# A perceiver kernel with another beginning: x first, then the weights, then the context by quarters, and the rotary tables at the front of the key stage

## The chip, the cores and the metric

The kernel runs on one core of a Trainium2 chip. The metric is the time of one execution on the device in microseconds (us). Several executions are timed; the profile comes from one of them.

## The reference, cut to what matters

The whole computation is four layers of cross attention, self attention and feed-forward over 256 latent rows of width 256, with a context of 4096 rows. The change is in the cross attention of the first layer and in what is done ahead of it:

```python
x = x + L0_xattn(layernorm(x), ctx, Wq, Wk, Wv, Wo, q_norm_w, k_norm_w)

def L0_xattn(x, context, Wq, Wk, Wv, Wo, q_norm_w, k_norm_w):
    q = heads(x @ Wq.T)          # 16 heads of width 16
    k = heads(context @ Wk.T)
    v = heads(context @ Wv.T)
    q = rms_norm(q, q_norm_w)    # q * rsqrt(mean(q*q) + 1e-6) * w
    k = rms_norm(k, k_norm_w)
    q = apply_rope(q, q_cos, q_sin)   # concat[t1*cos - t2*sin, t2*cos + t1*sin]
    k = apply_rope(k, k_cos, k_sin)
    attn = softmax(q @ k.T * 16 ** -0.5)
    return merge(attn @ v) @ Wo.T
```

The other layers follow: `L0_attn`, `L0_ffn`, then `L1_xattn` and so on. They are computed as before; only a few waits and the order of some allocations differ in them.

## The kernel before, in words

The program is a row of blocks. In a block each of the five engines has its own instruction list, and a block ends when all engines have come to its end (the branch rows at line 105 are these ends). A value that crosses from one engine to another inside a block is guarded by a counter (`Counter`), on which the reader waits.

**The opening.** `perceiver` (line 2764 on) opens with a block in which SP issues all DMAs of the beginning in one row: x, the identity matrix, the nine DMAs of the first area, then the context. The first area holds `Wq`, `Wk`, `Wv`, `Wo` (256 KB each), the rotary tables `q_cos`, `q_sin` (8 KB each), `k_cos`, `k_sin` (128 KB each, laid out 128 x 32 x 8, so that each contiguous run is 8 floats, 32 bytes) and the 32 norm weights. The context (4 MB, transposed) comes in eight DMAs of 512 KB, two for each quarter of 1024 columns, all counted by one counter (`start_context`, line 1590). GpSimd writes the ones of the value tile meanwhile. Then come a block that waits for x and the identity (`start.wait()`), a block in which VectorE makes `ones`, `unit_rows`, `ident16` and `adder`, and a block that waits for the first area (`area.loading.wait()`).

**Layer norm.** `layer_norm` (line 260 on) is one block: VectorE takes the statistics of x, ScalarE a square root, TensorE four transposes, and VectorE and ScalarE copy the result to `xnT`. SP issues the DMAs of the next layer's area in the same block (`core.ahead.loading.issue`), among them `fco_w` of 1 MB.

**The tables.** `rotary_heads` (line 2316 on) spreads the norm weights over the partitions with a small matmul and a copy (one block, `products`), and multiplies eight tables with them on VectorE (another block, line 2333).

**The key stage.** `norm_and_split` (line 2019 on) is one block over nine jobs: job 0 projects the queries (2 row tiles of 128), jobs 1 to 8 project the keys (4 row tiles each, from the context). For each job TensorE projects (line 2084), ScalarE copies and squares (2135, 2136), VectorE sums the squares (2232), inverts the roots (2196), scales (2206), rotates the first halves (2212, 2213, 2214), GpSimd multiplies for the second halves (2172, 2173) and VectorE adds them (2219). Two jobs later TensorE turns the rows into columns (2095), and the columns are split in three bf16 parts (ScalarE 2121, 2122, 2151; VectorE 2226, 2239; GpSimd 2179), which SP stores in DRAM (2288). Between the jobs TensorE makes 16 of the 32 value tiles (line 1717). TensorE's list of this block begins with one wait for the whole context:

```python
            @block.tensor
            def _(pe):
                if core.context_in is not None:
                    pe.wait_ge(*core.context_in)
```

In the list `part`, `full`, `rows` and `out` are rings of buffers. A rotation of the first half goes through a buffer `a`:

```python
    nc.vector.tensor_tensor(a[:, 0:tiles[n]], r1, table(n, 0), ALU.mult)
    chain(nc.vector.tensor_tensor(b[:, 0:tiles[n]], r2, table(n, 1), ALU.mult))
    chain(nc.vector.tensor_tensor(o1, a[:, 0:tiles[n]], b[:, 0:tiles[n]], ALU.subtract))
```

**The score stage.** `exponentials` (line 1741 on) loads the stacked keys of each head back from DRAM, computes each row's maximum first and then the exponentials and their mix with the values. It is the longest stage of the layer. `layer1_cross` uses the same key stage without rotation; `layer2_cross` and `layer3_cross` use `split_columns`.

## Time and profile before

| what | value |
|---|---|
| median of 3 executions | 2094.51 us |
| lowest, highest | 2086.9, 2098.82 us |
| the profiled execution | 2092.85 us |
| its span (first to last recorded instruction) | 2091.0 us |
| mean granted TensorE clock | 0.913 of full |
| TensorE (PE) busy | 1792.4 us, 86% |
| VectorE (DVE) busy | 1281.4 us, 61% |
| ScalarE (ACT) busy | 1020.2 us, 49% |
| GpSimd (POOL) busy | 159.5 us, 8% |

The shares are means over stages with different limits, and say little of the first 30 us, which are 1.4% of the span. In the page, PEld is the weight load of TensorE, SPq and PEq are the sequencers of SP and TensorE. The clock is given as a share of the full 2.4 GHz; 0.50 is the level of 1.2 GHz.

### The profile page before, as it was taken

The page shows a single profiled execution, that of the slowest core. Times are in us where ns is not written, and L with a number is a line of the kernel's source. Part 1 is how long each engine was busy: PE and PEld are TensorE (multiplying, and loading weights), DVE is VectorE, ACT ScalarE, POOL GpSimd, SP SyncE. Part 2 cuts the span into 40 slices and gives each one's busy share as a digit, 9 for nine tenths or more (in the row PEclk, how much of TensorE's full clock was granted, in tenths as well). Part 3 has the DMA queues.
Part 4 walks back from the last instruction along what each step waited for, and adds up shares of the span by engine and source line. Part 5 has one row for each costly group of instructions (what it writes and reads, how often), then busy time and mean ns, then how long its engine had stood idle before and what let it go on. Part 6 is the DMA issues. An engine that isn't in the chain of part 4 may idle for free. (4 is left out here: it accounts for less than half of the span.)

```text
span 2091.0 us, 32536 instructions
## 1 busy us (share of the span) xinstructions
PE 1792.4 (86%) x11884; PEld 1041.9 (50%) x11884; DVE 1281.4 (61%) x3407; ACT 1020.2 (49%) x1559; POOL 159.5 (8%) x478
## 2 busy tenths in 40 slices
PE   4669998887499997799989998788699999937499
PEld 3544444666144446688724443544244444424388
DVE  3958885566588853322288885334888888447300
ACT  2636665437366652211146665323377777805122
POOL 1410000001100000000000000000021212100000
PEclk9889999999599996799979999899699999958699
DMA  4263320002733201154282320544412121000342
GB/s 136 83 139 61 61 51 3 19 16 71 167 63 62 52 1 51 56 190 143 74 217 62 61 52 1 182 146 130 128 31 47 38 41 32 2 3 1 109 133 86
DMA packets 97398, 156.86 MB, mean 75 GB/s; under 512 B 18930, under 2 KB 80685, under 8 KB 90608
## 3 DMA queue, kind: packets, MB, share of 16 engines
q1 hardware_dynamic: 97232, 154.71, 27.9%
q8 instruction: 97, 1.59, 0.3%
q14 instruction: 69, 0.57, 0.1%
HBM read 127.18 MB, written 27.00 MB: 74 GB/s over the span
## 5 line engine op out<-in xcount | busy, mean ns | idle before, releaser
L2572 DVE MAX8 I-16600cand<-psum 128x8 f32<-128x128 f32 x1024 | 232.9, 290 | 41.2 <-PE psum L2407 37.4
L1882 DVE TENSOR_REDUCE I-1122pm<-psum 128x1 f32<-128x512 f32 x256 | 172.3, 691 | 39.4 <-PE psum L1784 36.5
L1882 DVE TENSOR_REDUCE I-6503pm<-psum 128x1 f32<-128x512 f32 x256 | 172.7, 691 | 36.2 <-PE psum L1784 32.4
L1882 DVE TENSOR_REDUCE I-11876pm<-psum 128x1 f32<-128x512 f32 x256 | 172.8, 691 | 23.5 <-PE psum L1784 19.7
L2492 ACT ACTIVATE I-16598penalty<-psum 128x1024 bf16<-128x1024 f32 x128 | 131.1, 1025 | 99.0 <-PE psum L2428 98.2
L1859 ACT ACTIVATE I-6501pT<-psum 128x1024 f32<-128x1024 f32 x128 | 131.1, 1024 | 85.4 <-PE psum L1810 85.0
L1859 ACT ACTIVATE I-11874pT<-psum 128x1024 f32<-128x1024 f32 x128 | 131.1, 1024 | 80.8 <-PE psum L1810 80.4
L1859 ACT ACTIVATE I-1120pT<-psum 128x1024 f32<-128x1024 f32 x128 | 131.0, 1024 | 62.6 <-PE psum L1810 62.1
L2499 ACT ACTIVATE I-16599p<-psum 128x1024 f32<-128x1024 f32 x128 | 130.3, 1018 | 2.1 <-PE psum L2445 1.8
L149 PE MATMUL psum<-wv,ctxT 128*128 128x256 f32 x384 | 108.2, 445 | 16.4 <-PEq L105 16.4
L1784 PE MATMUL psum<-I-6500ks,I-5814qs 96*128 96x512 bf16 x256 | 103.6, 407 | 21.4 <-DMA I-6500ks<-key_parts 19.3
L1784 PE MATMUL psum<-I-11870ks,I-11869qs 96*128 96x512 bf16 x256 | 103.7, 407 | 8.5 <-DVE I-11876pm L1882 6.0
L149 PEld LDWEIGHTS psum<-wv,ctxT 128*128 128x128 f32 x384 | 85.3, 227 | 37.2 <-issue 21.4
L2407 PE MATMUL psum<-I-16589ks,I-16587qs 96*128 96x512 bf16 x256 | 90.0, 409 | 14.3 <-DVE I-16600cand L2572 9.5
L1784 PE MATMUL psum<-I-1119ks,I-204qs 96*128 96x512 bf16 x256 | 97.6, 385 | 4.3 <-DVE I-1122pm L1882 4.1
L1818 PE MATMUL psum<-I-11874pT,vp 128*32 128x256 f32 x1024 | 82.4, 394 | 0.5 <-ACT I-11874pT L1859 0.5
L1818 PE MATMUL psum<-I-6501pT,vp 128*32 128x256 f32 x1024 | 82.1, 392 | 0.5 <-ACT I-6501pT L1859 0.5
L1818 PE MATMUL psum<-I-1120pT,vp 128*32 128x256 f32 x1024 | 81.8, 391 | 0.8 <-ACT I-1120pT L1859 0.8
L2453 PE MATMUL psum<-I-16599p,vp 128*32 128x256 f32 x1024 | 81.8, 391 | 0.5 <-ACT I-16599p L2499 0.5
L2428 PE MATMUL psum<-I-16588qt,I-16589ks 100*128 100x256 bf16 x512 | 78.6, 276 | 2.2 <-ACT I-16598penalty L2492 1.1
L2438 PE MATMUL psum<-I-16587qs,I-16589ks 99*128 99x256 bf16 x512 | 78.1, 274 | 0.7 <-ACT I-16599p L2499 0.5
L1810 PE MATMUL psum<-I-11869qs,I-11870ks 99*128 99x256 bf16 x512 | 78.6, 276 | 0.0
(645 smaller groups left out, 3199.3 us busy)
## 6 DMA issues: line engine op xcount, KB each, us to landing
I-15482up_w<-in_L_ffn_w SPq DMA_DIRECT2D x8, 1024.0 KB, 9.5
I-15483down_w<-in_L_ffn_w SPq DMA_DIRECT2D x8, 1024.0 KB, 9.1
I-29783up_w<-in_L_ffn_w SPq DMA_DIRECT2D x8, 1024.0 KB, 5.0
I-29784down_w<-in_L_ffn_w SPq DMA_DIRECT2D x8, 1024.0 KB, 7.6
I-10703up_w<-in_L_ffn_w1T SPq DMA_DIRECT2D x8, 896.0 KB, 4.7
I-10704gated_w<-in_L_ffn_w3T SPq DMA_DIRECT2D x8, 896.0 KB, 6.9
I-10705down_w<-in_L_ffn_w2T SPq DMA_DIRECT2D x8, 896.0 KB, 9.0
key_parts<-I-271part SPq DMA_DIRECT2D x16, 384.0 KB, 2.9
```

What stands on the lines that cost most here:

```text
L149: last = nc.tensor.matmul(bank[:, j * D:(j + 1) * D], self.core.ctxT[:, k, at:at + P], self.core.wv[:, k, :], start=k == 0, stop=k == DT - 1)
L1784: nc.tensor.matmul(core.bank[4 + r % 2], qs[0:STACK, h, t * P:(t + 1) * P], keys.of(h)[0:STACK, c * BANK:(c + 1) * BANK], start=True, stop ...
L1810: last = nc.tensor.matmul(core.bank[2 * (i % 2) + u // 2][:, (u % 2) * T:(u % 2 + 1) * T], keys.of(h)[:, k * P:(k + 1) * P], qs[:, h, :], ...
L1818: last = nc.tensor.matmul(core.bank[6 + h % 2][32 * u:32 * u + 32, 0:T], values.vp[:, g * QUAD + u, h * VW:h * VW + 32], pT[:, i % 2, u * ...
L1859: nc.scalar.activation(pT[:, i % 2, :].rearrange("p (a b) -> p a b", b=BANK), core.psum[:, 2 * (i % 2):2 * (i % 2) + 2, :], ACT.Exp, scale ...
L1882: nc.vector.tensor_reduce(pm[:, h % 2, t, c:c + 1], core.bank[4 + r % 2], AX.X, ALU.max).then_inc(*topped.step())
L2407: nc.tensor.matmul(core.bank[r % 2], qs[0:STACK, h, t * P:(t + 1) * P], keys.of(h)[0:STACK, c * BANK:(c + 1) * BANK], start=True, stop=Tru ...
L2428: last = nc.tensor.matmul(core.bank[2 + u // 2][:, (u % 2) * T:(u % 2 + 1) * T], keys.of(h)[:, k * P:(k + 1) * P], qt[:, h, :], start=True ...
L2453: last = nc.tensor.matmul(core.bank[6 + h % 2][32 * u:32 * u + 32, 0:T], vp[:, g * QUAD + u, h * VW:h * VW + 32], p[:, i % 2, u * T:(u + 1 ...
L2492: nc.scalar.activation(penalty[:, i % 2, :].rearrange("p (a b) -> p a b", b=BANK), core.psum[:, 2:4, :], ACT.Relu, scale=-HUGE).then_inc(* ...
L2499: nc.scalar.activation(p[:, i % 2, :].rearrange("p (a b) -> p a b", b=BANK), core.psum[:, 4:6, :], ACT.Exp, scale=scale).then_inc(*exped.s ...
L2572: last = nc.vector.max(ranks[:, c * IN_TILE + u, :], sets[:, u])
```

## The change

The first block issues x and the identity alone, and waits for them; VectorE fills `ones` and `unit_rows` beside it. SP then issues the first area and quarters 0 and 1 of the context in the block of layer norm, and quarters 2 and 3 and the next layer's area at the head of the key stage. The blocks that waited for the area and for x, the two blocks of the tables and the block of `ident16` and `adder` are gone: that work is now at the head of TensorE's and VectorE's lists in the key stage, behind a wait for the area. Each quarter of the context has a counter of its own, and TensorE waits for a quarter when it comes to it. The first product of a rotation is written into `out` (`o1`) and `a` is gone. `norm_and_split` now hands back its block as a function `front`; for the rotary and the normed layer that block still stands alone. The parts of `Keys` that fetch a piece of a head early (`fetch_piece`) are used by none of the layers here (`keys` is `None` in both that could).

```diff
+class First:
+    def issue(self, sp):
+        self.weights.issue(sp)
+        self.core.area_in = self.weights.landed.sem, self.weights.count
+        self.core.context_in = []
+        start_context(self.core, sp, self.context, (0, 1))
+
+    def issue_rest(self, sp):
+        start_context(self.core, sp, self.context, (2, 3))
+        self.core.ahead.loading.issue(sp)
+        self.core.first = None
...
 def layer_norm(...):
             def _(sp):
+                if core.first is not None:
+                    core.first.issue(sp)
...
-def start_context(core, sp, src):
-    landed = core.counter("context_landed")
+def start_context(core, sp, src, quarters):
     cut = S // 4
-    for c in range(0, S, cut):
+    for c in (q * cut for q in quarters):
+        landed = core.counter(f"context_landed{c // cut}")
         for k in range(DT):
             sp.dma_start(core.ctxT[:, k, c:c + cut], src[k * P:(k + 1) * P, c:c + cut]).then_inc(*landed.step(16))
-    core.context_in = landed.sem, landed.count
+        core.context_in.append((landed.sem, landed.count))
...
-        layer_norm(core, spare=core.spare.UNITS)
+        layer_norm(core, later=core.first is not None, spare=core.spare.UNITS)
...
 def norm_and_split(...):
-                if core.context_in is not None:
-                    pe.wait_ge(*core.context_in)
+            opening[0](pe)
                 def project(n):
+                if n >= 1 and start % (S // 4 // P) == 0:
+                    pe.wait_ge(*core.context_in[start // (S // 4 // P)])
...
                     for v in values.share(n, N + 4):
+                    pe.wait_ge(*core.context_in[v * P // (S // 4)])
                         values.make(pe, v, banks=(3, 7))
...
-                    nc.vector.tensor_tensor(a[:, 0:tiles[n]], r1, table(n, 0), ALU.mult)
+                nc.vector.tensor_tensor(o1, r1, table(n, 0), ALU.mult)
                     chain(nc.vector.tensor_tensor(b[:, 0:tiles[n]], r2, table(n, 1), ALU.mult))
-                    chain(nc.vector.tensor_tensor(o1, a[:, 0:tiles[n]], b[:, 0:tiles[n]], ALU.subtract))
+                chain(nc.vector.tensor_tensor(o1, o1, b[:, 0:tiles[n]], ALU.subtract))
...
+    def spread_norms(pe):
+        pe.wait_ge(*core.area_in)
+        nc.tensor.matmul(core.bank[7][:, 0:2 * HD], core.one_row, w["norms"], start=True, stop=True).then_inc(*spread_out.step())
+        pe.wait_ge(*widened.reached(1))
+
+    def make_tables(dve):
+        dve.wait_ge(*core.area_in)
+        dve.wait_ge(*spread_out.reached(1))
+        nc.vector.tensor_copy(wide[:], core.bank[7][:, 0:2 * HD]).then_inc(*widened.step())
...
+        nc.vector.tensor_copy(core.ident16[:], core.ident[:])
+        chain(nc.vector.tensor_copy(core.adder[:], core.ident[:, 0:32]))
...
 def perceiver(...):
                 start.issue(sp)
-                area.loading.issue(sp)
-                start_context(core, sp, dram["ctxT"])
+                sp.wait_ge(start.landed.sem, start.count)
...
-        start.wait()
...
+        core.first = First(core, area.loading, dram["ctxT"])
         for i, (layer, _) in enumerate(layers):
+            if i > 0:
             area.loading.wait()
```

SP's list, from the program's start, before the change:

```order
L181 DMA x<-in_x 128x2x256
L181 DMA ident<-in_ident 128x128
L181 DMA area<-in_L_xattn_Wq 128x2x256
...
L181 DMA area<-in_L_xattn_norms 1x32
L1597 DMA ctxT<-in_ctxT 128x1024 x8
...
L105 UNCONDITIONAL_BRANCH [waits late_weights]
...
L105 UNCONDITIONAL_BRANCH [waits weights_in0]
...
L181 DMA area<-in_L_attn_wq 128x2x64
...
L181 DMA area<-in_L_attn_fco_b 1x256
L105 UNCONDITIONAL_BRANCH
```

and with it:

```order
L181 DMA x<-in_x 128x2x256
L181 DMA ident<-in_ident 128x128
L105 UNCONDITIONAL_BRANCH [waits late_weights]
...
L181 DMA area<-in_L_xattn_Wq 128x2x256
...
L181 DMA area<-in_L_xattn_norms 1x32
L1630 DMA ctxT<-in_ctxT 128x1024 x4
L105 UNCONDITIONAL_BRANCH
...
L1630 DMA ctxT<-in_ctxT 128x1024 x4
L181 DMA area<-in_L_attn_wq 128x2x64
...
L181 DMA area<-in_L_attn_fco_b 1x256
```

`late_weights` counts x and the identity, `weights_in0` the first area. The wait for x now stands ahead of the area's DMAs, half of the context's DMAs has moved behind the end of layer norm, and the next area's DMAs have moved out of layer norm's block into the key stage.

TensorE's list from the end of layer norm on, before the change:

```order
L2325 MATMUL psum<-area,ones 128x32
L105 UNCONDITIONAL_BRANCH
L2069 UNCONDITIONAL_BRANCH [waits barrier_Pool_Activation_PE_DVE_SP_release]
L2084 MATMUL psum<-area,xnT 128x256 [waits context_landed]
L2084 MATMUL psum<-area,xnT 128x256 x3
L1717 MATMUL psum<-area,ctxT 128x256 x2
```

and with it:

```order
L2379 MATMUL psum<-area,ones 128x32 [waits weights_in0]
L2146 MATMUL psum<-area,xnT 128x256 [waits norms_widened]
L2146 MATMUL psum<-area,xnT 128x256 x3
L1750 MATMUL psum<-area,ctxT 128x256 [waits context_landed0]
L1750 MATMUL psum<-area,ctxT 128x256
L2146 MATMUL psum<-area,ctxT 128x256 [waits context_landed0]
```

The small matmul and the first projection are now in one block, and the wait for the whole context has become a wait for its first quarter, behind the projection of the queries.

## Rows read from the trace of the kernel before

**Rows 1.** Busy time by stretch of 20 us (engines, granted clock, DMA share, GB/s)

```profile
0.00:20.00 20.00, 0.00 (x0) 0.00 (x0) 1.68 (x8) 0.32 (x1) 1.58 (x6) 1.00 0.82 196
60.00:80.00 20.00, 13.88 (x62) 11.15 (x61) 19.86 (x23) 14.20 (x39) 10.62 (x8) 0.91 0.43 107
```

**Rows 2.** Timeline of SP's issues, 0 to 30 us (start, length, instruction)

```profile
1.24 0.45 SPq L181 DMA_DIRECT2D ident<-in_ident  x1
1.73 0.43 SPq L181 DMA_DIRECT2D area<-in_L_xattn_Wq  x1
...
5.28 4.39 SPq L181 DMA_DIRECT2D area<-in_k_sin  x1
9.71 2.36 SPq L181 DMA_DIRECT2D area<-in_L_xattn_norms  x1
12.12 4.26 SPq L1597 DMA_DIRECT2D ctxT<-in_ctxT  x8
19.67 0.38 SPq L181 DMA_DIRECT2D area<-in_L_attn_wq  x1
...
24.33 0.29 SPq L181 DMA_DIRECT2D area<-in_L_attn_fco_b  x1
```

**Rows 3.** Timeline of VectorE, ScalarE and TensorE, 17 to 34 us

```profile
18.17 0.64 DVE L2784 TENSOR_TENSOR adder<-adder,ident 128x32 f32<-128x32 f32 x3
...
23.37 0.37 ACT L318 COPY xnT<-psum 128x256 f32<-128x256 f32 x1 [2.18 <-PE psum L308]
...
25.13 0.49 PEld L2325 LDWEIGHTS psum<-area,ones 1*128 1x128 f32 x2 [2.20 <-issue]
...
25.80 0.19 DVE L2326 COPY I-205wide<-psum 128x32 f32<-128x32 f32 x1 [2.43 <-PE psum L2325]
26.31 0.18 DVE L2333 TENSOR_TENSOR I-210qc<-area,I-205wide 128x16 f32<-128x16 f32 x1 [0.32 <-PEq L105]
...
27.66 0.42 DVE L2333 TENSOR_TENSOR I-209ks<-area,I-205wide 128x256 f32<-128x256 f32 x1
...
28.38 3.75 PE L2084 MATMUL psum<-area,xnT 128*128 128x256 f32 x8 [2.62 <-PEq L105]
...
31.93 1.47 PE L1717 MATMUL psum<-area,ctxT 128*128 128x256 f32 x4
...
32.87 0.69 DVE L2232 TENSOR_REDUCE I-265total<-I-260sq 128x32 f32<-128x512 f32 x1 [4.78 <-ACT I-260sq L2136]
```

**Rows 4.** DMAs of the context: issued at 12.12, 12.53 and 15.94 us (KB, us to landing)

```profile
ctxT<-in_ctxT SPq DMA_DIRECT2D x1, 512.0 KB, 4.2
ctxT<-in_ctxT SPq DMA_DIRECT2D x1, 512.0 KB, 5.1
ctxT<-in_ctxT SPq DMA_DIRECT2D x1, 512.0 KB, 9.8
```

**Rows 5.** Stretches of 0.5 us (last column: GB/s moved)

```profile
1.50:2.00 0.50, 0.00 (x0) 0.00 (x0) 0.00 (x0) 0.00 (x0) 0.50 (x2) 1.00 0.15 29
2.00:2.50 0.50, 0.00 (x0) 0.00 (x0) 0.00 (x0) 0.00 (x0) 0.11 (x1) 1.00 0.60 154
2.50:3.00 0.50, 0.00 (x0) 0.00 (x0) 0.00 (x0) 0.00 (x0) 0.00 (x0) 1.00 1.06 365
3.00:3.50 0.50, 0.00 (x0) 0.00 (x0) 0.00 (x0) 0.00 (x0) 0.00 (x0) 1.00 0.55 166
```

**Rows 6.** The DMA that stores the result, alone on its queue (us to landing)

```profile
out<-x SPq DMA_DIRECT2D x1, 256.0 KB, 2.1
```

**Rows 7.** VectorE's groups of the key stage, 28 to 125 us, shapes apart

```profile
L2214 DVE TENSOR_TENSOR I-259out<-I-261a,I-262b 128x512 f32<-128x512 f32 x8 | 10.2, 1269 | 0.3
L2212 DVE TENSOR_TENSOR I-261a<-I-258rows,I-206kc 128x512 f32<-128x512 f32 x8 | 6.6, 827 | 0.0
```

**Rows 8.** Stretches at the start of two score stages (first layer, then second)

```profile
130.00:152.00 22.00, 17.35 (x75) 10.67 (x74) 14.26 (x24) 5.07 (x14) 0.77 (x4) 1.00 0.84 142
565.00:570.00 5.00, 4.11 (x7) 0.72 (x7) 4.73 (x9) 0.00 (x0) 0.77 (x4) 0.50 1.05 182
```

More of the change, by code:

```diff
@@ L1671, in _ @@
                 sp.wait_ge(c.sem, c.count)
-    return front, whole.reached(len(items))
+    return front, [], [whole.reached(len(items))], None
 def project_columns(core, w, srcT, width):
@@ L1696 @@
 LATE = 16
-RING = 5
 LARGEST_RING = 4
@@ L1738, in stack_queries, with exponentials @@
         row += times * HD
-def exponentials(core, oT, qs, queries, keys, values, scale, front=None):
+def exponentials(core, oT, qs, queries, keys, values, scale, front):
     nc = core.nc
@@ L1762, in exponentials @@
         with core.block() as block:
-            if front is not None:
-                front[0](block)
+            front[0](block)
             @block.sync
@@ L1798, in shift @@
                     if i == 0:
-                        if front is not None:
-                            pe.wait_ge(*front[1])
+                        for emptied in front[2]:
+                            pe.wait_ge(*emptied)
                         pe.wait_ge(*keys.ones_in())
@@ L1821, in mix @@
                     last.then_inc(*mixed.step())
+                for emptied in front[1]:
+                    pe.wait_ge(*emptied)
                 for v in range(values.early, waiting):
@@ L2016, in layer3_cross, with norm_and_split @@
     cross(core, w, biased_heads, 1.0 / float(HD) ** 0.5, largest)
-def norm_and_split(core, w, values, queries, eps, store_k, store_q, rotation=None, gain=None):
+def norm_and_split(core, sb, w, values, queries, keys, eps, store_k, store_q, rotation=None, gain=None,
+                   opening=(lambda pe: None, lambda dve: None)):
     nc = core.nc
@@ new lines, in norm_and_split @@
+    total, root = sb("total", [P, 2, STEP * NH]), sb("root", [P, 2, STEP * NH])
+    mean = [sb(x, [P, DT * NH]) for x in ("mean_q", "mean_k")]
+    small = sb("small", [P, 1])
+    full = sb("full", [P, RING, BANK])
+    part = sb("part", [P, PARTS, RING, BANK], BF16)
+    heads = lambda x, n: x[:, 0:tiles[n], :].rearrange("p t (h w) -> p (t h) w", w=HD)
+    batch = lambda n: heads(rows[:, n % ROWS, :, :], n)
+    wide = lambda x, n: x[:, 0:tiles[n] * NH].unsqueeze(2).to_broadcast([P, tiles[n] * NH, HD])
@@ L2282, in _ @@
-            @block.sync
-            def _(sp):
-                for i in range(N * DT):
-                    n, f = divmod(i, DT)
-                    sp.wait_ge(*rest[f].reached(n + 1))
-                    for dst, src in jobs[n][5](f, part[:, :, i % RING, 0:tiles[n] * P]):
-                        sp.dma_start(dst, src).then_inc(*stored[i % RING].step(16))
-                    if i == 2 * DT - 1:
-                        for q in range(DT):
-                            sp.wait_ge(*stored[q].reached(stores_by(q, RING)))
-                        queries.fetch(sp)
-                for r in range(RING):
-                    sp.wait_ge(stored[r].sem, stored[r].count)
-                sp.wait_ge(*queries.all_in())
@@ L2298, in normed_heads @@
-def normed_heads(core, store_k, store_q, w, values, queries, keys):
-    norm_and_split(core, w, values, queries, 1e-5, store_k, store_q, gain=(w["gain"], w["gain_b"]))
+                    if scales:
+                        scale(n - 2)
+                    if norming:
+                        norms(n - 1)
+                    if scales:
+                        rotate(n - 2)
+                    if 3 <= n < N + 3:
+                        second_half(n - 3)
+                    if leaves:
+                        leave(n - 4, 0)
+                        leave(n - 4, 1)
+                else:
+                    if scales:
+                        scale(n - 2)
+                    if leaves:
+                        leave(n - 4, 0)
+                        leave(n - 4, 1)
+                    if norming:
+                        norms(n - 1)
+                    if n >= 5:
+                        low(n - 5)
@@ L2303, in layer1_cross, with normed_heads @@
+    return front, [kept.reached(before[N]), whole.reached(N * DT)], [], (rows, out)
+def normed_heads(core, sb, store_k, store_q, w, values, queries, keys):
+    return norm_and_split(core, sb, w, values, queries, keys, 1e-5, store_k, store_q, gain=(w["gain"], w["gain_b"]))
 def layer1_cross(core, w):
@@ L2456, in mix @@
                         last.then_inc(*mixed.step())
-                    pe.wait_ge(*front[1])
+                    for emptied in front[2]:
+                        pe.wait_ge(*emptied)
                     pe.wait_ge(*queries.all_in())
```

496 lines of the change are left out of this document (255 added, 241 removed).

## The prediction

> **What bounds the kernel now.** I read three things in this order: busy time by stretch, then the timeline of the first 34 us, then the landings of the DMAs. In the first 20 us no compute engine is busy for more than 1.68 us, while the DMA engines are busy for 0.82 of the time; in the key stage it is the other way round, VectorE is busy for 19.86 of 20 us [rows 1]. So the beginning waits, and from the key stage on an engine sets the pace. What ends after the key stage's front moves with the front: the question is when TensorE may start its first projection, which is at 28.38 us now [rows 3]. (By the key stage VectorE has work without a gap, which follows that start at a fixed distance: its first sum of squares begins at 32.87, 4.49 us later [rows 3].)
>
> What does that start wait for? Not for the data. The eighth and last context DMA is issued at 15.94 and lands 9.8 later, at 25.7 [rows 2, 4]. The timeline shows a chain of blocks instead. SP issues until 16.38 (12.12 + 4.26), since `k_sin` alone holds it for 4.39 us and the norms for 2.36 [rows 2], and nobody leaves the first block before SP does. VectorE's constants end at 18.81 (18.17 + 0.64) [rows 3]; layer norm's block begins at 19.67 [rows 2]. Its arithmetic ends at 23.74 (23.37 + 0.37) [rows 3], but SP's issues of the next area end at 24.62 (24.33 + 0.29) [rows 2], so SP holds this block too. The small matmul begins at 25.13 with its weight load, its copy is done at 25.99 (25.80 + 0.19), the tables take from 26.31 to 28.08 (27.66 + 0.42), and 0.30 later the projection begins [rows 3].
>
> From these come prices for the end of a block: 0.30 and 0.32 us behind VectorE, 0.51 behind SP (24.62 to 25.13), and 0.86 for two ends in a row (18.81 to 19.67), 0.43 each [rows 2, 3].
>
> **The change, part by part.**
>
> *SP waits for x before it issues the area.* No row shows when x lands. From below: x and the identity are 320 KB, 328 thousand bytes, and the stretches up to 3.0 us moved 14 + 77 + 183 = 274 thousand bytes, up to 3.5 us 357 thousand [rows 5]; they lie first in the queue, so the last byte comes at about 3.2 us. From above: a 256 KB store alone on its queue lands 2.1 us after its issue begins [rows 6]; the identity is issued at 1.24 [rows 2], and behind x it may take 2.7, so 3.9. I take 3.4, near the first, with ends 3.2 and 3.9. One block end later (0.43) SP issues `Wq` at 3.85 in place of 1.73: everything that SP does from there is 2.1 us later (1.9 to 2.6). I take the same lengths for its rows, also the 4.39 of `k_sin`, since x and the identity were through the engines before that row began at 5.28.
>
> *Layer norm beside the issues.* SP ends the norms' row at 12.07 now, so at 14.2. Four context DMAs in place of eight follow, half of 4.26 or 2.1, to 16.3. Layer norm (4.07 from 19.67 to 23.74) runs from 3.9 to 8.0 beside that, and costs nothing; without SP's row above it, it would be the bound at 8.0. The next area's DMAs are out of this block. Block end at 0.51: the key stage's block begins at 16.8.
>
> *The area's landing.* The small matmul now waits for it. The first context DMA, behind the area in the queue, lands at 16.3 (12.12 + 4.2), the last at 25.7, so each 512 KB takes 1.35 us, and the area is in before 15.0; after its last issue at 12.07 it needs some 1.5. So it lands between 13.6 and 15.0, and with the change between 15.7 and 17.1. Against 16.8 that costs between 0 and 0.3; I take 0.1.
>
> *Small matmul, copy, first projection in one block.* 25.13 to 25.99 is 0.86, and a semaphore to TensorE 0.1, less than a block end. 16.8 + 0.1 + 0.86 + 0.1 = 17.9. The first projection moves from 28.38 to 17.9, **10.5 us earlier**; with x at 3.9 and the area at 17.1 it is 9.8, with x at 3.2 and no wait for the area 10.8.
>
> *The tables and constants on VectorE's list.* Copy done at 17.8; tables 1.77; five constants at 0.21 each (three in 0.64 [rows 3]) 1.1 with their waits 0.3: VectorE is free at 21.0. Its first sum is wanted at 17.9 + 4.49 = 22.4. Cover of 1.4 us: nothing lost. The two memsets lie beside the wait for x.
>
> *Quarters of the context.* Quarter 0 lands with the second DMA, at 12.53 + 5.1 = 17.6 now [rows 4], so at 19.7. TensorE wants it 3.55 after the first projection's start (28.38 to 31.93 [rows 3]), at 21.4. Cover of 1.7 us. The last quarter is issued 0.5 to 1 us later than in an unbroken row, and even 4 us after 25.7 is far ahead of the seventh job, which VectorE reaches after 80 us. The queue is never empty meanwhile: quarter 1 lands around 22.7, quarter 2 is issued by 18. SP has 10 more DMAs in the key stage's block ahead of its first store; they end before 26, and the stores come behind VectorE's work, tens of us later. The next area (with 1 MB `fco_w`) is wanted only in the next layer.
>
> *`a` is gone.* Line 2212 writes with a stride now, and 2214 reads with one. 2214 wrote with a stride before, and takes 1.27 us in the mean where 2212 takes 0.83 [rows 7]; most of that difference is GpSimd beside it. Bounds: 8 x (1.27 - 0.83) = 3.5 us lost, and 8 x 0.1 won if a contiguous write had cost something. I take 0. Twenty-odd waits of TensorE on counters long reached, and three more in each later layer, stand ahead of matmuls that are held by other things: 0 (at most 0.3 together). Nothing else in later layers changes its work.
>
> **The sum.** The profiled execution took 2092.85, of which 2091.0 is span. The end of `norm_and_split` no longer waits for the queries, which gives 0 to 0.2, taken as 0.1: 10.5 + 0.1 = 10.6. 2092.85 - 10.6 = 2082.2; it stood 1.7 under the median, so against the median 2094.5 - 10.6 = **2083.9**. A measurement of this kernel can tell about 0.5%, or 10.5 us, from no change: the forecast lies on that bound.
>
> **A rule on the clock.** The granted clock reads 1.00 over the first layer's score stage and 0.50 in the same place of the second layer's [rows 8], so the level is not the same at equal work. The Trainium skill ("TensorE: Matmul & The Clock Gate", "Part 1: The HAM clock gate") says that the gate watches how busy the array was and that its count runs free, not starting with the kernel. By row alone the stages shift as one piece and the sum stands; by that rule a shift of 10 us can also turn a stretch from one level to the other, which is the fourth rival.
>
> **The rivals.**
> 1. *Less comes in.* The first quarter or the area lands late, because the DMAs restart from an empty queue. For: two covers of 1.7 and 0.3 us only. Against: the queue carried 365 GB/s within 1 us of its first bytes [rows 5]. If quarter 0 comes later by 3.3 us than I take it costs 1.6 (3.3 less the cover of 1.7); with x at 3.9 (0.5) and the area at 17.2 (0.3) another 0.8. Gain 10.6 - 2.4 = 8.2: 2086.3. Chance 0.22.
> 2. *The rotation in place is slower.* All of the 3.5 us, since VectorE has no slack there: 2087.4. Against it: 2214 already shows strided writes. Chance 0.06.
> 3. *More comes in.* `k_cos` and `k_sin` find the engines less loaded and SP is held for less than 6.75 us (4.39 + 2.36): 2 us less gives 2081.9. Chance 0.14, with runs in which the clock falls kindly.
> 4. *The clock turns against it* (this one ends slower). Place: the beginning of the first layer's score stage, 130 to 152 now, where TensorE is busy 17.35 of 22 us at 1.00 [rows 8]. At 0.50 that work takes 34.7, 12.7 more than the stretch; behind it TensorE is the bound and each us at the lower level costs one more. From 10.6 lost on it is slower than before. With the stretch and 13 us more at 0.50: 2083.9 + 25.7 = 2109.6. For: the second layer shows 0.50 at this place. Against: there TensorE stood idle long ahead of it and then waited on VectorE; the order of work ahead of the first layer's is unchanged. Chance 0.03.
>
> The rest, 0.55, is the forecast with a gain of 9.5 to 12.
>
> **How the numbers follow.** Predicted 2084. Range: the forecast's own is 2082.5 to 2085, but three executions shown spread from 2086.9 to 2098.8, so a median moves by some 4 us either way; with rivals 1 to 3 in, it goes from 2078 to 2091. Faster by over 0.5%: half of the forecast (0.28), rival 3 (0.14) and a fifth of rival 1 (0.05), rounded 0.48. Slower: 0.03 from rival 4. Within: the rest, 0.49.
>
> **What would show it.** SP's `Wq` at 3.7 to 4.5; the small matmul at 16.5 to 17.2; the first projection at 17.5 to 18.7; no idle time of TensorE of over 0.5 us at its first context matmul; VectorE's first sum 4.5 after the projection; the key stage's store end 10.5 earlier than now and the same distance kept to the end. Wrong if SP is held by `k_sin` for another time than 4.39, if VectorE comes late to its first sum, if 2276 or 2278 (the new lines of 2212 and 2214) take 0.1 more each, or if the first 200 us gain 10 and the end does not.

## The result, and the profile after

| | before | with the change |
|---|---|---|
| median of 11 runs each, us | 2093.56 (2086.9 to 2099.59) | 2081.55 (2078.87 to 2086.31) |
| ratio, 95% interval | | 0.9945 [0.9934, 0.9956] |
| profiled execution, span, us | 2091.0 | 2078.3 |
| first projection starts, us | 28.38 | 16.80 |
| first layer's score stage starts, us | 135.04 | 123.51 |

The kernel is faster by 11.5 us (9.2 to 13.8 by the interval), 0.55% (0.44 to 0.66). That is just over the half per cent that the prediction took as the least that can be told from no change, and the interval reaches below it. The forecast was a gain of 10.6 and 2083.9 us.

SP's timeline of the changed kernel, the rows that answer to [rows 2] (start, length, instruction):

```profile
0.74 0.44 SPq L181 DMA_DIRECT2D x<-in_x  x1
1.23 0.45 SPq L181 DMA_DIRECT2D ident<-in_ident  x1
4.22 0.37 SPq L181 DMA_DIRECT2D area<-in_L_xattn_Wq  x1
...
7.70 3.46 SPq L181 DMA_DIRECT2D area<-in_k_sin  x1
11.21 2.37 SPq L181 DMA_DIRECT2D area<-in_L_xattn_norms  x1
13.62 4.06 SPq L1630 DMA_DIRECT2D ctxT<-in_ctxT  x8
17.72 0.44 SPq L181 DMA_DIRECT2D area<-in_L_attn_wq  x1
```

`Wq` is issued at 4.22, after x and the identity are in, against 1.73 before. The eight context DMAs are one group here because the view joins neighbours of one line, but a block end lies between the fourth, issued until 15.40, and the fifth, issued from 15.79.

The timeline of TensorE and VectorE, 15 to 28 us, which answers to [rows 3] (in brackets: idle time before, and what ended it):

```profile
15.84 0.60 PE L2379 MATMUL psum<-area,ones 1*128 1x32 f32 x2 [7.98 <-PEq L105]
16.56 0.19 DVE L2385 COPY I-143wide<-psum 128x32 f32<-128x32 f32 x1 [8.66 <-PE psum L2379]
16.80 3.78 PE L2146 MATMUL psum<-area,xnT 128*128 128x256 f32 x8 [0.36 <-DVE I-143wide L2385]
...
18.94 0.65 DVE L2397 TENSOR_TENSOR adder<-adder,ident 128x32 f32<-128x32 f32 x3
20.38 1.51 PE L1750 MATMUL psum<-area,ctxT 128*128 128x256 f32 x4
...
21.38 0.69 DVE L2296 TENSOR_REDUCE I-158total<-I-154sq 128x32 f32<-128x512 f32 x1 [1.79 <-ACT I-154sq L2199]
...
27.86 1.21 DVE L2296 TENSOR_REDUCE I-158total<-I-154sq 128x64 f32<-128x1024 f32 x1
```

The small matmul, its copy and the projection are 0.99 us in one block (15.81, where its weight load begins, to 16.80); two blocks of tables stood between them before. VectorE is through with tables and constants at 19.59 (18.94 + 0.65), and its first sum begins at 21.38, 4.58 after the projection: the idle time ahead of it is ended by ScalarE's squares, not by the tables. TensorE shows no idle time at its first context matmul (20.38), so quarter 0 was in.

Its landing, from the context's second and eighth DMA, issued at 14.03 and 17.24 (KB, us to landing):

```profile
ctxT<-in_ctxT SPq DMA_DIRECT2D x1, 512.0 KB, 5.1
ctxT<-in_ctxT SPq DMA_DIRECT2D x1, 512.0 KB, 10.1
```

Quarter 0 is in at 19.1 and wanted at 20.38. The last quarter lands at 27.3, 10.5 us after the first projection began. The compute now runs beside the context's transfer. Before, it began 2.7 us after the transfer's end (25.7 against 28.38).

Where the shift goes from there, by the start of marks in the two profiles (us):

| mark | before | after | earlier |
|---|---|---|---|
| first projection | 28.38 | 16.80 | 11.6 |
| VectorE's second sum of squares (L2232, now L2296) | 39.38 | 27.86 | 11.5 |
| score stage, first matmul | 135.04 | 123.51 | 11.5 |
| square root of a layer norm | 442.3 | 430.8 | 11.5 |
| the same, second layer | 867.4 | 855.9 | 11.5 |
| third layer | 1312.1 | 1299.0 | 13.1 |
| fourth layer | 1865.3 | 1852.5 | 12.8 |
| end of the span | 2091.0 | 2078.3 | 12.7 |

What is won by 16.80 is still there at 28, at 124 and at 856 us, to a tenth. The last 1.2 us come in between 1036 and 1312, in stages whose order of work is the same in both. That stretch takes 276.2 us before and 274.7 with the change; over the profiles of all kernels in this document it takes 274.6 to 278.0, so these 1.5 us are within what executions differ by, and not shown to be the change's. The last stage took 133.7 before and 134.6 to 135.4 in every other profile, so the ends of two profiles compare to some 2 us only.

VectorE's groups of the key stage, 8 to 125 us, shapes apart, which answer to [rows 7] (busy us, mean ns, idle before):

```profile
L2278 DVE TENSOR_TENSOR I-153out<-I-153out,I-155b 128x512 f32<-128x512 f32 x8 | 10.2, 1269 | 0.3
L2276 DVE TENSOR_TENSOR I-153out<-I-152rows,I-144kc 128x512 f32<-128x512 f32 x8 | 6.6, 827 | 0.0
```

1269 and 827 ns, as before: writing the first product into `out` costs nothing.

### The profile page after: what moved, and what is told of

Same layout as the page of the kernel before. It is cut to its first block and busy times, and to the rows that moved or that the text cites. A ratio compares the mean times of both kernels' runs of the same rounds, so it can differ in the third digit from the quotient of the medians.

```text
span 2078.3 us, 32505 instructions
## 1 busy us (share of the span) xinstructions
PE 1789.3 (86%) x11884; PEld 1039.9 (50%) x11884; DVE 1281.5 (62%) x3407; ACT 1020.3 (49%) x1559; POOL 159.5 (8%) x478
## 5 line engine op out<-in xcount | busy, mean ns | idle before, releaser
L2638 DVE MAX8 I-16547cand<-psum 128x8 f32<-128x128 f32 x1024 | 233.6, 292 | 40.6 <-PE psum L2472 36.8
L1922 DVE TENSOR_REDUCE I-1068pm<-psum 128x1 f32<-128x512 f32 x256 | 172.3, 691 | 39.4 <-PE psum L1822 36.4
L1922 DVE TENSOR_REDUCE I-6447pm<-psum 128x1 f32<-128x512 f32 x256 | 172.7, 691 | 36.2 <-PE psum L1822 32.3
L1922 DVE TENSOR_REDUCE I-11820pm<-psum 128x1 f32<-128x512 f32 x256 | 172.7, 691 | 22.1 <-PE psum L1822 18.3
L2558 ACT ACTIVATE I-16545penalty<-psum 128x1024 bf16<-128x1024 f32 x128 | 131.2, 1025 | 99.1 <-PE psum L2493 98.3
L1899 ACT ACTIVATE I-6445pT<-psum 128x1024 f32<-128x1024 f32 x128 | 131.1, 1025 | 85.2 <-PE psum L1848 84.8
L1899 ACT ACTIVATE I-11818pT<-psum 128x1024 f32<-128x1024 f32 x128 | 131.2, 1025 | 79.3 <-PE psum L1848 78.9
L1899 ACT ACTIVATE I-1066pT<-psum 128x1024 f32<-128x1024 f32 x128 | 131.0, 1025 | 62.5 <-PE psum L1848 62.1
L2565 ACT ACTIVATE I-16546p<-psum 128x1024 f32<-128x1024 f32 x128 | 130.3, 1018 | 1.7 <-PE psum L2510 1.4
L1822 PE MATMUL psum<-I-6444ks,I-5760qs 96*128 96x512 bf16 x256 | 103.6, 407 | 21.2 <-DMA I-6444ks<-key_parts 19.2
L149 PE MATMUL psum<-wv,ctxT 128*128 128x256 f32 x384 | 107.7, 444 | 16.1 <-PEq L105 16.1
```

The source lines that it names most:

```text
L149: last = nc.tensor.matmul(bank[:, j * D:(j + 1) * D], self.core.ctxT[:, k, at:at + P], self.core.wv[:, k, :], start=k == 0, stop=k == DT - 1)
L1822: nc.tensor.matmul(core.bank[4 + r % 2], qs[0:STACK, h, t * P:(t + 1) * P], keys.of(h)[0:STACK, c * BANK:(c + 1) * BANK], start=True, stop ...
L1899: nc.scalar.activation(pT[:, i % 2, :].rearrange("p (a b) -> p a b", b=BANK), core.psum[:, 2 * (i % 2):2 * (i % 2) + 2, :], ACT.Exp, scale ...
L1922: nc.vector.tensor_reduce(pm[:, h % 2, t, c:c + 1], core.bank[4 + r % 2], AX.X, ALU.max).then_inc(*topped.step())
L2558: nc.scalar.activation(penalty[:, i % 2, :].rearrange("p (a b) -> p a b", b=BANK), core.psum[:, 2:4, :], ACT.Relu, scale=-HUGE).then_inc(* ...
L2565: nc.scalar.activation(p[:, i % 2, :].rearrange("p (a b) -> p a b", b=BANK), core.psum[:, 4:6, :], ACT.Exp, scale=scale).then_inc(*exped.s ...
```

## The experiments

Lines of an edit that are left out are marked by `...`. The theory the experiments were to test: the beginning is a chain, SP's issues, block ends, small matmul, first projection, and what ends after it moves with it, one for one. The rivals: that the quarters of the context alone bring the gain; that the tables' place or the missing `a` does; or that x alone ahead brings nothing. Edits are against the changed kernel unless something else is said. "Second sum" is VectorE's second sum of squares, at 39.38 before and 27.86 with the change.

### The whole context awaited at the front

```diff
             opening[0](pe)
+            for landed in core.context_in:
+                pe.wait_ge(*landed)
```

> The changed kernel, but TensorE waits for all four quarters ahead of the first projection. Theory (the early start rests on the quarters): the last quarter lands at 27.3 us in the changed kernel, so the first projection moves from 16.8 to some 27.4 and nearly the whole gain goes: 10.6 us more than the changed kernel, 2092. Rival (the ends of blocks alone held the start before, so the quarters matter little, since before all the data was in at 25.7 against a start at 28.4): under 2 us more, 2081.5 to 2083.5.

Measured: 2092.86 against 2093.02, ratio 0.9999 [0.999, 1.0008]. The timeline of TensorE:

```profile
27.78 3.75 PE L2148 MATMUL psum<-area,xnT 128*128 128x256 f32 x8 [11.11 <-DMA ctxT<-in_ctxT]
```

One wait takes all of the gain: the projection stands 11.11 us for the last quarter. With x alone ahead, the tables moved and `a` gone, but the context awaited as a whole, the kernel takes the time of the one before.

### The quarters alone, on the kernel before

The kernel before, with a counter for each quarter and the waits at the quarter's first use; order of loading and blocks as before.

```diff
-                if core.context_in is not None:
-                    pe.wait_ge(*core.context_in)
-
                 def project(n):
                     src, weight, start = jobs[n][:3]
+                    if n >= 1 and start % (S // 4 // P) == 0:
+                        pe.wait_ge(*core.context_in[start // (S // 4 // P)])
...
                     for v in values.share(n, N + 4):
+                        pe.wait_ge(*core.context_in[v * P // (S // 4)])
```

> The kernel before with the quarters alone: four counters for the context, and TensorE waits for a quarter when it comes to it; every DMA is issued as before. Theory (before, the ends of blocks held the start and the data was in 2.7 us ahead of it): no change, 2093 within 1. Rival (the wait at the head cost time before too): 1 to 3 us less.

Measured: 2094.2 against 2093.15, ratio 1.0004 [0.9993, 1.0016]. TensorE's timeline:

```profile
28.18 3.56 PE L2085 MATMUL psum<-area,xnT 128*128 128x256 f32 x8 [2.63 <-PEq L105]
```

As expected the quarters alone bring nothing: the idle time ahead of the projection is ended by a block end. These two runs together say that neither half of the change is worth anything without the other. In the kernel before, the blocks hold the start to 28.4 and the data is in at 25.7; in the run above, the blocks are gone and the data holds it to 27.8. Only with both gone it comes at 16.8.

### Quarters 2 and 3 in layer norm's block again

```diff
-        start_context(self.core, sp, self.context, (0, 1))
+        start_context(self.core, sp, self.context, (0, 1, 2, 3))
...
     def issue_rest(self, sp):
-        start_context(self.core, sp, self.context, (2, 3))
```

> The changed kernel, but quarters 2 and 3 are issued in the block of layer norm, so that SP holds its end for four more issues (13.62 + 4.06 = 17.68 in place of 15.40). Theory: the small matmul moves from 15.8 to 18.1, the first projection from 16.8 to 19.1: 2.3 us more, 2083.8. Rival (the area's landing holds the start, not SP's row): no change.

Measured: 2084.2, ratio 0.9956 [0.9943, 0.9969]. SP's timeline:

```profile
14.15 4.31 SPq L1629 DMA_DIRECT2D ctxT<-in_ctxT  x8
```

SP ends these at 18.46, the projection begins at 19.87 and the second sum at 30.75, 2.9 later than with the change (0.5 of it because the row begins at 14.15 in place of 13.62). SP's issues hold the block, each DMA with about half a us.

### The tables in blocks of their own

```diff
+    with core.block() as block:
+        block.tensor(spread_norms)
+        @block.vector
+        def _(dve):
+            dve.wait_ge(*spread_out.reached(1))
+            nc.vector.tensor_copy(wide[:], core.bank[7][:, 0:2 * HD]).then_inc(*widened.step())
+    with core.block() as block:
+        block.vector(make_tables)
...
```

> The changed kernel, but the spreading of the norm weights is a block of its own and the tables with the constants are another, ahead of the key stage. Theory: the path gets a block end of 0.3, tables of 1.8, constants of 1.1 and a second block end of 0.3, less the semaphore: first projection at 20.1, 3.3 us more, 2084.8. Rival (VectorE at the front of the key stage was late already, so nothing was hidden): no change.

Measured: 2086.95, ratio 0.9968 [0.9957, 0.9979]. The timeline:

```profile
20.36 3.75 PE L2146 MATMUL psum<-area,xnT 128*128 128x256 f32 x8 [3.90 <-PEq L105]
```

The projection is 3.56 later than in the changed kernel: the tables and constants, hidden on VectorE there, stand on the path, and two block ends with them.

### `a` put back

```diff
-                nc.vector.tensor_tensor(o1, r1, table(n, 0), ALU.mult)
+                nc.vector.tensor_tensor(a[:, 0:tiles[n]], r1, table(n, 0), ALU.mult)
```

(and the subtraction reads `a`.)

> The changed kernel with the buffer a restored: the first product of a rotation is written without a stride, and the subtraction reads it without one. Theory: no change, 0.83 and 1.27 us in the mean for the two lines as in both profiles, 2081.5 within 0.5. Rival (writing in place costs): up to 3.5 us less.

Measured: 2083.81 (2079.88 to 2092.35), ratio 0.9961 [0.9947, 0.9975]. VectorE's groups of its key stage, shapes apart:

```profile
L2278 DVE TENSOR_TENSOR I-153out<-I-155a,I-156b 128x512 f32<-128x512 f32 x8 | 10.2, 1270 | 0.3
L2276 DVE TENSOR_TENSOR I-155a<-I-152rows,I-144kc 128x512 f32<-128x512 f32 x8 | 6.6, 828 | 0.0
```

1270 and 828 ns against 1269 and 827. The interval of the time overlaps that of the changed kernel and would by itself not tell; the rows do, as both products take the same time with `a` and without. Its projection began at 17.24, 0.44 after that of the changed kernel, with the same opening: SP was held 4.13 us by `k_sin` here, 3.46 there.

### x and the area in one row again

`First` is issued in the first block, right behind x, so that SP waits for x only after the nine DMAs of the area and four of the context.

```diff
-                if core.first is not None:
-                    core.first.issue(sp)
...
+        core.first = First(core, area.loading, dram["ctxT"])
         with core.block() as block:
...
                 start.issue(sp)
+                core.first.issue(sp)
                 sp.wait_ge(start.landed.sem, start.count)
...
-        core.first = First(core, area.loading, dram["ctxT"])
```

> The changed kernel, but SP issues x, the identity, the area and quarters 0 and 1 in one row in the first block. Theory (what was won by x alone is layer norm beside SP's issues): the first block ends when SP does, at 13.9 (as the fourth context issue before), layer norm runs from 14.3 to 18.4, the first projection begins at 19.7: 2.9 us more than the changed kernel, 2084.4. Rival (waiting for x first costs as much as it brings, since SP issues the area 2.5 us later): no change, or up to 1 us less.

Measured: 2085.46, ratio 0.9959 [0.9946, 0.9972]. `Wq` is issued at 1.73, the small matmul begins at 17.99, the projection at 18.95, the second sum at 29.48, 1.6 after that of the changed kernel. So x alone ahead is worth about 2 us in the rows (2.9 by the two ratios, with overlapping intervals): SP starts 2.5 later, but the 4 us of layer norm lie beside its issues. The start came 0.75 earlier than expected (19.7), as `k_sin` held SP for 3.73 and not 4.39.

### Tables with runs of 1 KB

`k_cos` and `k_sin` are laid out so that each partition reads one run of 1 KB in place of 32 runs of 32 bytes. The order of loading stays.

```diff
-            w[f"{x}_{f}"] = take([P, tiles, HD // 2], kxn(d[f"{x}_{f}"]))
+            w[f"{x}_{f}"] = take([P, tiles, HD // 2], d[f"{x}_{f}"].rearrange("p (t n) -> p t n", n=HD // 2))
...
```

> The changed kernel, but the four rotary tables lie in DRAM row by row of the tile, so that k_cos and k_sin are read in runs of 1 KB and not of 32 bytes. Theory (runs of 32 bytes hold SP at k_sin and at the norms): each issue takes 0.5 us, SP's row ends at 10.7 in place of 15.4, the first projection begins at 12.2: 4.6 us less than the changed kernel, 2076.9. Rival (SP is held by the bytes that are under way, 1.3 MB, however they are cut): under 1 us less.

Measured: 2079.62, ratio 0.9934 [0.9921, 0.9947]. SP's timeline, and TensorE's:

```profile
7.43 0.43 SPq L181 DMA_DIRECT2D area<-in_k_sin  x1
7.90 0.34 SPq L181 DMA_DIRECT2D area<-in_L_xattn_norms  x1
...
11.54 0.63 PE L2379 MATMUL psum<-area,ones 1*128 1x32 f32 x2 [3.88 <-DMA area<-in_L_xattn_norms]
```

SP is through both in 0.81 us where it took 5.88 (7.70 to 13.58), and the front is 4.3 earlier (projection at 12.53); what holds it now is the area's landing. The Trainium skill ("DMA: Bandwidth & Descriptors", "Why small descriptors are slow") puts a fixed overhead on every packet, so that the same bytes take longer in small ones. These rows go the same way (5.88 us against 0.81 for the same bytes), but what they show is the time for which the issuing queue is held, not the transfer. The expectation's rival, that SP is held by the bytes however they are cut, is out. The measured time is only some 2 us lower than with the change, with overlapping intervals. The marks of its profile are 5.3 us earlier than those of the changed kernel at 1019 us and 2.0 at 1297: the stretch between them takes 278.0 us here, 274.7 in the changed kernel and 276.2 before, with the same work. Up to 1019 us the shift against the kernel before is 16.6 to 16.9, and it is 16.7 again at 1849. The step at the front is shown; what it is worth at the end is not settled by this run, whose interval (11.1 to 16.5 us) also holds the expected gain of 16.1.

### The same on the kernel before

> The kernel before with the four tables in long runs. Theory: SP's first row ends at 11.0 in place of 16.4 (21 issues at 0.5), and what follows in blocks moves with it, so the first projection begins at 23.0: 5.4 us less than before, 2087.6. Rival (the context now lands behind that, at 20 or later, with its issues at the same data rate, and holds the start): 2 to 4 us less.

Measured: 2089.4, ratio 0.9981 [0.997, 0.9992]. TensorE's timeline:

```profile
23.77 3.50 PE L2084 MATMUL psum<-area,xnT 128*128 128x256 f32 x8 [2.62 <-PEq L105]
```

The projection is 4.6 earlier (23.77 for 28.38), and the second sum 5.3. The time gained is 4 us (1.7 to 6.3): the issue time of these two tables was on the path before, too. Theory (5.4) and rival (2 to 4) both lie in that interval; the row decides, since the idle time ahead of the projection is ended by a block end and not by the context. The 0.8 by which the projection misses the expected 23.0 is SP in layer norm's block: the DMA `own` holds it for 3.47 us, where it was 2.66.

### Only what the first two jobs need ahead, with long runs

The area is split: norms, `Wq`, `Wk`, `Wv` and the queries' tables ahead of quarter 0, the keys' tables and `Wo` behind quarter 1, and the keys' tables are made only when VectorE comes to the first context job.

```diff
-        self.weights.issue(sp)
-        self.core.area_in = self.weights.landed.sem, self.weights.count
+        pairs = self.weights.pairs
+        needed = Loading(self.core, "weights_in0", [pairs[i] for i in (0, 8, 4, 5, 1, 2)])
+        needed.issue(sp)
+        self.core.area_in = needed.landed.sem, needed.count
...
-        start_context(self.core, sp, self.context, (0, 1))
+        start_context(self.core, sp, self.context, (0,))
...
+        start_context(self.core, sp, self.context, (1,))
+        rest = Loading(self.core, "late_weights", [self.weights.pairs[i] for i in (6, 7, 3)])
+        rest.issue(sp)
```

> As e6, and only Wq, the norms, q_cos, q_sin, Wk, Wv and quarter 0 are issued in the block of layer norm; quarter 1, k_cos, k_sin, Wo and the rest follow at the head of the key stage, and VectorE makes the key tables behind its first sum of squares, where it stands idle for 4.8 us. Theory: SP's row ends at 8.3, beside layer norm; the first projection begins at 9.8: 7 us less than the changed kernel, 2074.5. Rival (quarter 0 or the key tables come late then and TensorE or VectorE waits): 4.6 to 5 us less, as e6.

Measured: 2072.92 (2071.25 to 2079.13), ratio 0.99 [0.9886, 0.9914]; the profiled execution is the longest of them, 2079.13. Its timeline of TensorE and VectorE:

```profile
15.08 2.07 PE L1756 MATMUL psum<-area,ctxT 128*128 128x256 f32 x4 [0.89 <-DMA ctxT<-in_ctxT]
...
16.95 5.09 PE L2152 MATMUL psum<-area,ctxT 128*128 128x256 f32 x16
...
19.40 0.42 DVE L2393 TENSOR_TENSOR I-139kc<-area,I-138wide 128x256 f32<-128x256 f32 x1 [3.72 <-DMA area<-in_L_xattn_Wo]
...
23.64 0.35 DVE L2266 RECIPROCAL I-154root<-I-154root 128x32 f32<-128x32 f32 x1 [2.81 <-ACT I-154root L2213]
```

The projection begins at 10.42, 6.4 earlier than with the change, but the second sum only 3.2 (24.64). The late tables are not what holds it: VectorE stands 3.72 us for them, but it is through with them at 20.83 and then stands another 2.81 us for ScalarE, which follows TensorE. TensorE loses the 3.2. It stands 0.89 for quarter 0, its four matmuls of the values take 2.07 in place of 1.51, and the sixteen of the first keys 5.09 in place of 3.62. One matmul of this shape lasts 0.63 us if it starts by 19.1 and 0.38 behind that, while the granted clock in the profile reads 1.00 over both.

### The split with the short runs

> The split of e8 with the tables in runs of 32 bytes as in the changed kernel. Theory (short runs cost only where something waits behind them): the first projection begins at 9.8 again; the key tables land at some 17.5 and are made by 19, before VectorE is wanted at 19.9: 7 us less, 2074.5. Rival (the short runs slow quarter 0, or VectorE comes late by more than 1 us): 3 to 6 us less.

Measured: 2078.96, ratio 0.993 [0.9918, 0.9942]. VectorE's timeline:

```profile
22.38 0.42 DVE L2393 TENSOR_TENSOR I-139kc<-area,I-138wide 128x256 f32<-128x256 f32 x1 [6.79 <-DMA area<-in_L_xattn_Wo]
```

The projection begins at 10.33, as with long runs, yet the tables come 3 us later (22.38 for 19.40), and here VectorE is late with them: from 22.38 on it has no idle time up to the second sum at 24.84, while TensorE's first keys run from 16.08 to 19.70. So this kernel and the first profile of the one above have their second sums 0.2 us apart for two different reasons. The theory (7 us less than the changed kernel) missed, the rival (VectorE late, 3 to 6 less) came in with about 3. The first engine to start says little; the one that has no idle time later says more.

### Quarter 0 ahead of most of the area

Of the split kernel with long runs: only `Wq` and `Wk` ahead of quarter 0, then `Wv`, norms and the queries' tables, then the keys' tables and `Wo`, then quarter 1.

```diff
-        needed = Loading(self.core, "weights_in0", [pairs[i] for i in (0, 8, 4, 5, 1, 2)])
+        needed = Loading(self.core, "weights_in0", [pairs[i] for i in (0, 1)])
...
         start_context(self.core, sp, self.context, (0,))
+        needed.pairs = [pairs[i] for i in (2, 8, 4, 5)]
+        needed.issue(sp)
```

> As e8, but quarter 0 is issued behind Wq and Wk and ahead of Wv, the norms, q_cos and q_sin, and quarter 1 behind k_cos, k_sin and Wo. In e8 TensorE stood for 0.9 us until 15.08 for quarter 0 and ran its first keys at 1.2 GHz, and VectorE was held until 19.40 by the rest of the area. Theory (quarter 0's landing sets the pace of the first keys): it lands some 1.5 us earlier, the second sum of squares begins before 24.0 in place of 24.64, and the score stage before 119 in place of 121.74: 1 to 3 us less than e8, 2070 to 2072. Rival (the clock's level decides there, not the landing): as e8, 2073 within 2.

Measured: 2081.18, ratio 0.9941 [0.992, 0.9963]. TensorE's timeline:

```profile
13.97 0.63 PE L2389 MATMUL psum<-area,ones 1*128 1x32 f32 x2 [6.31 <-DMA area<-in_q_sin]
```

A miss for the theory (2070 to 2072) and for the rival (2073): the small tables were issued by 7.97, behind the 1 MB of quarter 0 and the 256 KB of `Wv`, and the small matmul waits for them to 13.97. The projection begins at 14.96 and the second sum at 25.31. The expectation put the slow first keys of the split kernel down to 1.2 GHz; that rests on the length of its matmuls alone (0.63 us against 0.38), since the granted clock reads 1.00 there.

### The best one again

> e8 once more, unchanged: its profiled execution took 2079.1 us and its three others 2071.3 to 2073.4, while the second sum of squares in the profile, 14.7 us earlier than before, speaks for 2078.4. Theory (the time follows the second sum of squares, and in e8's other executions quarter 0 came in time for TensorE, so that the sum came at 21 to 22): two kinds of executions again, some at 2071 to 2075 and some at 2078 to 2081. Rival (the four executions were few and kindly placed): a median of 2077 to 2080 over all.

Measured: 2073.07 (2071.22 to 2078.5), ratio 0.991 [0.9896, 0.9923]; profiled execution 2072.25. Twice the same kernel has come out about 1% under the one before, with intervals clear of the changed kernel's [0.9934, 0.9956]: it is faster than both, by some 20 and 8 us. The rival (a median of 2077 to 2080) is out. The theory's two kinds of executions show only roughly: three at 2071.2 to 2073.1, one at 2078.5, and one between them at 2076.45.

```profile
14.74 2.07 PE L1756 MATMUL psum<-area,ctxT 128*128 128x256 f32 x4 [0.24 <-DMA ctxT<-in_ctxT]
16.61 3.77 PE L2152 MATMUL psum<-area,ctxT 128*128 128x256 f32 x16
```

Quarter 0 still comes 0.24 us late, and the first keys take 3.77 where they took 5.09: that is most of the 1.7 us by which the second sum (22.98) is earlier than in the first profile of this kernel. It is 4.9 before that of the changed kernel, so the front carries 4.9 of the 8 us; for the rest see the last section.

## Why the prediction came out as it did

The forecast's mechanism was the right one; one of its terms was mis-sized, and a second partly made up for it.

- **x waited for.** Taken: landed at 3.4, `Wq` at 3.85, ends 3.2 and 3.9. Measured: `Wq` at 4.22. SP's wait for the identity ends 0.4 before that, at 3.8: near the upper end, 0.37 to the bad. I had taken the value near the count of bytes; the landing comes later than the bytes.
- **SP's rows.** This is the term of the sum that was mis-sized. I took the 4.39 us of `k_sin` over unchanged; it was 3.46. The norms' row was as taken (2.37 for 2.36). Over the eight profiles with 32-byte tables in this order the row took 4.39, 4.21, 4.17, 4.13, 3.88, 3.75, 3.73 and 3.46 (and 7.10 in the split alone, where it stands behind four of the context's DMAs), so it is no constant and varies between executions with the same opening (4.13 and 3.46). The row also varies where SP did not wait for x (3.73, x and area in one row), so the wait is not shown to shorten it. The prediction had named this as what would make it wrong; half of rival 3 (2 us less) came in.
- **Four context DMAs and the block end.** 1.78 for 2.1, 0.41 for 0.51.
- **The area's wait.** 0.1 taken, none seen: the small matmul begins with the block. Small matmul to projection 0.99 for 1.06.
- **The sum.** 0.37 later for x, 0.93 less for `k_sin`, 0.3 for the four DMAs, 0.1 each for block end, area and last step: 1.1 in all, and the projection at 16.8 for 17.9. The 0.1 for the end of `norm_and_split` does not show: the shift is 11.5 ahead of that end and 11.5 behind it. The gain at the front is 11.6 for 10.5 in this trace. By the runs it is 11.5 (9.2 to 13.8), which holds both values; 1 us of the 2.3 between 2083.9 and 2081.55 is the kernel before, whose median came out at 2093.56 and not 2094.5.
- **Covers.** VectorE was free at 19.6 with its sum at 21.4 (cover 1.8; 1.4 taken), quarter 0 came at 19.1 with its matmul at 20.4 (cover 1.3; 1.7 taken). Both held, and the experiments show what they would have cost: with the tables on the path 3.56, with tables that come late 6.79 of idle time on VectorE.
- **`a`.** Nothing, by the rows of both kernels; rival 2 is out.
- **The shift carried to the end.** To 0.2 up to 867 us, then 1.2 more. The clock did not turn against it (rival 4): the granted clock reads 1.00 from 118.5 to 140.5 and 0.50 from 553.3 to 558.3, as in the same places of [rows 8]. It does move single stages, below.
- **The signs.** `Wq` at 4.22 and no idle time at the first context matmul came as said. The small matmul at 15.81 and the first projection at 16.80 are each 0.7 below the ranges given for them, by the same mis-sized term.

What I did not see ahead is that the two halves need each other. The prediction compared the data (25.7) with the projection (28.38) and said that the data does not bound. That is right, but with the blocks gone it would be the next bound, only 2.7 us earlier. Of the 11.6 us, some 11 need both halves (27.78 without the quarters, 28.18 with them alone).

Over all runs the gain follows the shift of VectorE's second sum (us; gain from the ratio, against 2093):

| kernel | second sum earlier | gain |
|---|---|---|
| whole context awaited | 0.4 | 0.2 |
| quarters on before | 0.8 | -0.8 |
| long runs on before | 5.3 | 4.0 |
| tables apart | 7.9 | 6.7 |
| rest in layer norm's block | 8.6 | 9.2 |
| one row | 9.9 | 8.6 |
| `a` put back | 11.0 | 8.2 |
| the change | 11.5 | 11.5 |
| quarter 0 first | 14.1 | 12.3 |
| split alone | 14.5 | 14.7 |
| long runs | 16.1 | 13.8 |
| both, first and second time | 14.7, 16.4 | 20.9, 18.8 |

Each gain is known to 2 or 3 us (quarter 0 first: to 4.5). One for one holds within that for all but the last row, whose first measurement lies 6 us above it; the second, 2.4 above, is just inside its interval. The first profile of that kernel was of its slowest execution, and its span is 13.7 us shorter than before for a second sum 14.7 earlier; where the second sum lies in its faster executions was not seen.

## What to carry to other kernels

At a program's start, list what the first instruction of the pacing engine needs, and put nothing ahead of it on the issuing queue; time for which the queue is held by DMAs of short runs delays everything behind them. If a start is held by two things that end within 3 us of each other, removing one alone can measure as nothing (here 0.2 and -0.8 us for 11.5 together), so try them together before you drop either. Follow a gain at the engine that later has no idle time, not at the first instruction that moved.

## What the runs showed of the hardware

**The same stage at another clock.** The first layer's feed-forward stage, from one layer norm's root to the next, before (PE, PEld, DVE, ACT, POOL busy, granted clock, DMA share, GB/s):

```profile
442.30:474.20 31.90, 27.14 (x111) 20.82 (x110) 21.81 (x33) 7.65 (x16) 0.00 (x0) 0.88 0.09 26
...
788.00:867.40 79.40, 61.11 (x415) 50.89 (x414) 26.45 (x104) 15.65 (x34) 0.00 (x0) 0.69 0.11 34
```

and in the best kernel's second profile:

```profile
426.00:455.60 29.60, 24.84 (x112) 19.94 (x111) 21.97 (x34) 7.85 (x16) 0.00 (x0) 0.97 0.10 29
...
769.00:845.10 76.10, 58.13 (x416) 48.80 (x415) 26.44 (x104) 15.51 (x35) 0.00 (x0) 0.72 0.12 37
```

The same instructions take 29.6 us at 0.97 and 31.9 at 0.88, and in the second stage 76.1 at 0.72 and 79.4 at 0.69: together 5.6 us, more than the 4.1 that this profile's end gains (20.5 of span, 2091.0 to 2070.5) beyond its second sum (16.4); other stages give some of it back. The first profile of the same kernel shows the first of them short and the second long (79.5, from 771.6 to 851.1):

```profile
429.00:458.50 29.50, 24.73 (x111) 19.84 (x110) 21.89 (x34) 7.72 (x16) 0.00 (x0) 0.97 0.10 28
```

By the marks of all fourteen profiles here, the first stage takes 29.4 us in three, the split with long runs (twice) and the split alone, and 31.8 to 32.0 in the other eleven. Quarter 0 first is among the eleven, though it begins the stage at 427.6, between two of the three (426.2 and 428.5). So these 2.5 us go with the two kernels and not with the shift alone; what in them raises the clock is open. The second stage takes 76.2 in the best kernel's second profile, 76.0 with quarters 2 and 3 in layer norm's block, and 79.1 to 80.1 in the other twelve, the best kernel's first profile among them: these 3 us are a difference between executions. How often the best kernel has them is not on record, so of what it gains beyond its front some 2.5 us are seen in both of its profiles and the rest stays open. The rule of the prediction (the Trainium skill, "TensorE: Matmul & The Clock Gate", "Part 1: The HAM clock gate"), a count that does not start with the kernel, would allow such differences between executions; no run here tests it.

**A queue held by short runs.** With the area's nine DMAs in one row, `k_sin` and the norms behind it held SP for 5.8 to 6.8 us with 32-byte runs, and 0.8 with runs of 1 KB. Short runs are not all that holds it: in the changed kernel the 1 KB of `own`, behind the 1 MB of `fco_w`, holds SP for 4.20 us (21.62 to 25.82). Why the same row takes 3.46 in one execution and 4.39 in another is open.

**Small behind large.** 16 KB of tables, issued by 7.97 behind 1 MB of context and 256 KB of `Wv`, were waited for to 13.97, 6 us later.
